# Inverse softmax sums spread by paired fp32 selectors, and sixteen bias products computed in a later stage

## What was changed

The selector constants become fp32 and lie in the first constant transfer (CF grows by 512 KB, CB shrinks by 512 KB). The four split operations are gone; TensorE reads the fp32 inverse sums RS directly, with a selector of 64 partitions, so that matmuls alternate between the upper and the lower 64 rows of the array. Sixteen of the 24 folds, those of the feed-forward layers, move into the first row blocks (lane 0, quad 0) of the long quantised attention, four after every second block, into another PSUM bank.

```diff
-FOLDS += [(f"l2_f1_{t}", "l2_b3") for t in range(2 * FT)] + [(f"l3_f1_{t}", "l3_b2") for t in range(2 * FT)]
+LATE_FOLDS = [(f"l2_f1_{t}", "l2_b3") for t in range(2 * FT)] + [(f"l3_f1_{t}", "l3_b2") for t in range(2 * FT)]
...
+    pick = np.zeros((P, 4, P), np.float32)
+    pick_pair = np.zeros((P, 4, P), np.float32)
+    for at in (0, 64):
+        for u in range(4):
+            pick[at + 16 * u, u] = 1.0
...
-    pick = np.zeros((P, 8, P), np.float32)
-    pick_pair = np.zeros((P, 8, P), np.float32)
-    for u in range(8):
-        at = 16 * u
-        pick[at:at + 3, u] = 1.0
...
+                    if a is A_A1 and l == 0 and quad[0] == 0 and (t, g) in a.row_groups[1::2]:
+                        late_folds(a.row_groups.index((t, g)) // 2, len(a.row_groups) // 2)
...
+            def late_folds(i, n):
+                if i == 0:
+                    claim([4], "f1_biased", ALL)
+                each_time = len(LATE_FOLDS) // n
+                for k in range(i * each_time, (i + 1) * each_time):
+                    weight, bias = LATE_FOLDS[k]
+                    mm(BANK[0][:, k:k + 1], fold_weight(weight), vec(bias), start=True, stop=True).then_inc(folds_done, 1)
...
+            def spread_pairs(r, picks, sums, k):
+
+                for i in range(2):
+                    for b in range(2):
+                        side, u = slice(64 * b, 64 * b + 64), sums[2 * b + i] % 4
+                        last = mm(r[:, 512 * b + i * S:512 * b + i * S + S], picks[side, u, :], RS[side, k, :], start=True, stop=True)
+                return last
...
-                    pe.wait_ge(*sig["split"].next("pe", l))
-                r = next_of_three("quantised", l)
-                for i in range(4):
-                    last = mm(r[:, i * S:i * S + S], pick[:, 2 * i + ch, :], SPLIT[:, k % 4, :], start=True, stop=True)
-                last.then_inc(*sig["spread"].one(l))
+                    pe.wait_ge(*sig["inverted"].next("pe", l))
+                spread_pairs(next_of_three("quantised", l), pick, [2 * i + ch for i in range(4)], k % 4).then_inc(*sig["spread"].one(l))
...
+                        if a is A_A1 and l == 0 and quad[0] == 0:
+                            first = VECTORS.index("l2_bf1_0")
+                            dve.wait_ge(folds_done, len(FOLDS) + 1 + len(LATE_FOLDS))
+                            v.tensor_tensor(F1B[:, :], VEC[:, first:first + 4 * FT], BANK[0][:, 0:4 * FT], ALU.add).then_inc(*sig["f1_biased"].one(ALL))
...
-            def split(l, k):
-
-
-                dve.wait_ge(*sig["inverse"].next("dve", l))
-                whole = RS[:, k, :]
-                v.tensor_copy(TOP[:, :], whole).then_inc(*sig["top"].one(l))
-                dve.wait_ge(*sig["top"].last())
-                v.scalar_tensor_tensor(out=LESS[:, :], in0=TOP[:, :], scalar=f["small"][:, 3:4], in1=whole,
-                                       op0=ALU.mult, op1=ALU.subtract).then_inc(*sig["top"].one(l))
-                dve.wait_ge(*sig["top"].last())
-                v.tensor_copy(NEXT[:, :], LESS[:, :]).then_inc(*sig["top"].one(l))
-                dve.wait_ge(*sig["top"].last())
-                v.scalar_tensor_tensor(out=SPLIT[:, k, :], in0=NEXT[:, :], scalar=f["small"][:, 4:5], in1=LESS[:, :],
-                                       op0=ALU.mult, op1=ALU.subtract).then_inc(*sig["split"].one(l))
...
-            derived(F1B[:, :], VEC[:, first:first + 4 * FT], FOLDED[:, len(FOLDS) - 4 * FT:len(FOLDS)])
```

More of the change, by code:

```diff
@@ L332, in constants @@
     ones_wide[64:, 16:] = 1.0
-    small = np.zeros((P, 6), np.float32)
+    pick = np.zeros((P, 4, P), np.float32)
[3 more added lines that the diff above has]
+            pick[at + 16 * u, u] = 1.0
+            pick_pair[at + 16 * u, u, :64] = 1.0
+            pick_pair[at + 16 * u + 8, u, 64:] = 1.0
+    small = np.zeros((P, 3), np.float32)
     small[:, 0], small[:, 1], small[:, 2] = 1e-5, 1e-30, 1e-6
-    small[:, 3], small[:, 4] = feature % 8 != 0, feature % 8 == 2
     f32 = np.concatenate([center, mean, heads16, key_scale, heads8, ones_self.reshape(P, -1), ones_half.reshape(P, -1),
-                          ones_pair.reshape(P, -1), ones_wide, small], 1)
+                          ones_pair.reshape(P, -1), ones_wide, small, pick.reshape(P, -1), pick_pair.reshape(P, -1)], 1)
     minus = np.zeros((P, 8, P), np.float32)
@@ L346, in constants @@
     tops = np.stack([64 * v + near[:, None] == feature[None] for v in range(2)], 1).astype(np.float32)
-    pick = np.zeros((P, 8, P), np.float32)
-    pick_pair = np.zeros((P, 8, P), np.float32)
-    for u in range(8):
-        at = 16 * u
-        pick[at:at + 3, u] = 1.0
-        pick_pair[at:at + 3, u, :64] = 1.0
-        pick_pair[at + 8:at + 11, u, 64:] = 1.0
     ends = ROWS - BIAS_AT
@@ L373, in constants @@
                           dist.reshape(P, -1), tops.reshape(P, -1),
-                          ends_q.reshape(P, -1), ends_k.reshape(P, -1), pick.reshape(P, -1), pick_pair.reshape(P, -1)], 1)
+                          ends_q.reshape(P, -1), ends_k.reshape(P, -1)], 1)
     return np.ascontiguousarray(f32), np.ascontiguousarray(b16)
 F32_PARTS = dict(center=P, mean=P, heads16=8, key_scale=P, heads8=4, ones_self=128, ones_half=64,
-                 ones_pair=64, ones_wide=32, small=6)
+                 ones_pair=64, ones_wide=32, small=3, pick=4 * P, pick_pair=4 * P)
 B16_PARTS = dict(eye=P, fill=P, minus=8 * P, minus_pair=4 * P, dist=2 * P, tops=2 * P,
-                 ends_q=QT * (ROWS - BIAS_AT), ends_k=QT * 16 * (ROWS - BIAS_AT), pick=8 * P, pick_pair=8 * P)
+                 ends_q=QT * (ROWS - BIAS_AT), ends_k=QT * 16 * (ROWS - BIAS_AT))
 W_AT = {n: i * D for i, n in enumerate(SQUARE)}
@@ L395 @@
 square square1 logvar dev rstd exp den_read den_log inverse levels gate kmb packed packed_q repacked staged high mid kq
-scaled grown carried spun gained given normed summed stream read queries kread qb kb klb km vb vread vq rowmax maxhi maxparts mt o top split
-quantised gated rest rest_k part u result derived taken""".split()
+scaled grown carried spun gained given normed summed stream read queries kread qb kb klb km vb vread vq rowmax maxhi maxparts mt o inverted
+quantised gated rest rest_k part u result derived taken f1_biased""".split()
 def build(nc, xT, ctxT, probsT, mask, maskT, weights, narrow, vectors, steps, biases, cf, cb, outT):
@@ L454, in build @@
         MT = sb("MT", [P, LANES, S], BF16)
[L455 to L458, removed]
         R1, R2, R3 = (sb(f"R{i}", [P, 8192]) for i in (1, 2, 3))
@@ L511, in build @@
         minus_pair = c["minus_pair"].rearrange("p (h k) -> p h k", h=4)
-        pick = c["pick"].rearrange("p (u k) -> p u k", u=8)
-        pick_pair = c["pick_pair"].rearrange("p (u k) -> p u k", u=8)
+        pick = f["pick"].rearrange("p (u k) -> p u k", u=4)
+        pick_pair = f["pick_pair"].rearrange("p (u k) -> p u k", u=4)
         ends_q = c["ends_q"].rearrange("p (t o c) -> p t o c", t=QT, o=1).broadcast_to([P, QT, 16, ROWS - BIAS_AT])
@@ L1091, in fours @@
             def fours(a, l):
-                pe.wait_ge(*sig["split"].next("pe", l))
+                pe.wait_ge(*sig["inverted"].next("pe", l))
                 for g in range(2):
[L1094 to L1097, removed]
+                    spread_pairs(ring("quantised", l), pick_pair, a.units[4 * g:4 * g + 4], l).then_inc(*sig["spread"].one(l))
                     if 2 * l + g >= 2:
@@ L1350, in cols, with inverse @@
                     fn(to, of, ACT.Exp, scale=scale_of(a, a.groups[gi])).then_inc(*sig["exp"].one(l))
-            def inverse(l, den, k, log):
+            def inverse(l, den, k, log, done):
                 act.wait_ge(*sig["den"].next("act", l))
@@ L1356, in inverse @@
                 act.wait_ge(*sig[log].next("act", l))
-                fn(RS[:, k, :], LV[:, k, :], ACT.Exp, scale=-1.0).then_inc(*sig["inverse"].one(l))
+                fn(RS[:, k, :], LV[:, k, :], ACT.Exp, scale=-1.0).then_inc(*sig[done].one(l))
             def sums(a, l):
-                inverse(l, BANK[l], l, "den_read" if a.quant else "den_log")
+                inverse(l, BANK[l], l, *(("den_read", "inverted") if a.quant else ("den_log", "inverse")))
             def self_keys(l):
@@ L1382, in invert @@
             def invert(a, k):
-                inverse(k // 2, BANK[0], k % 4, "den_read")
+                inverse(k // 2, BANK[0], k % 4, "den_read", "inverted")
             def convert(a, k, ch):
@@ L1401, in inner @@
                 r = ring()
+                if name == "l2" and quad[0] == 0 and l == g == 0:
+                    act.wait_ge(*sig["f1_biased"].next("act", ALL))
                 act.wait_ge(*sig["inner"].next("act", l))
@@ L1427, in _ @@
             for q in range(QUADS):
+                quad[0] = q
                 other_layers(e, q)
@@ L1698, in cols @@
                 skip(a.step)
-            def split(l, k):
-                dve.wait_ge(*sig["inverse"].next("dve", l))
-                whole = RS[:, k, :]
```

(16 more changed lines are left out.)

## The program it belongs to

```python
# layer 2, twice: self attention (256 keys), then attention to a context (64 keys), 16 heads
sim  = einsum('bhid,bhjd->bhij', _fq(q, dq, 128.0, 8), _fq(k, dk, 128.0, 8)) * SCALE
attn = softmax(sim, axis=-1)
out  = einsum('bhij,bhjd->bhid', _fq(attn, dw, 0.0, 8), _fq(v, dv, 128.0, 8))   # attn rounded to 8 bits
...
# feed-forward of layer 2 (layer 3 has one of the same size, with silu)
hg = _ln(x, ln3_g, ln3_b) @ ff_w1 + ff_b1       # ln3_b @ ff_w1 is folded into the bias by the kernel
a, g = split(hg, 2); x = (a * gelu(g)) @ ff_w2 + ff_b2 + x
```

## Where the time went without the edit

| what | value |
|---|---|
| median of three executions | 1205.66 us |
| profiled execution, its span | 1197.45 us, 1195.7 us |
| TensorE matmul, VectorE, ScalarE busy | 956.8, 603.8, 578.6 us |
| four split operations (lines 1705, 1707, 1710, 1712), 24 times each | medians 0.294, 0.484, 0.293, 0.483 us |
| multiply and round behind a spread, on the chain: long attention (line 1733), short (line 1753) | 2.19 us, 1.14 us |
| 363 to 410 us (long attention, quad 0): PE, DVE, ACT busy, granted clock | 30.95, 44.06, 31.10 us, 0.96 |
| 490 to 504 us (short attention, quad 0): PE, DVE, ACT busy, granted clock | 8.97, 12.14, 9.00 us, 0.76 |
| 78.4 to 90.4 us (folds, layer 0): PE, DVE busy, granted clock | 11.48, 4.10 us, 0.64 |
| first 14.06 us | the transfer of NW lands at 14.06; the work of TensorE and VectorE on the first weights starts at 10.01, when W lands, and ends at 13.76 |

### One profiled run, no edit

One profiled execution on the slowest core, in us unless ns is written; L12 is line 12 of the kernel. 1 busy time (PEld: TensorE's weight loads), 2 busy tenths in 40 slices (PEclk: granted clock), 3 DMA queues, 4 the chain that ended last, 5 costly groups with the idle time before them and its releaser, 6 DMA issues.

```text
span 1195.7 us, 19580 instructions
## 1 busy us (share of the span) xinstructions
PE 956.8 (80%) x8426; PEld 581.7 (49%) x8426; DVE 603.8 (50%) x1025; ACT 578.6 (48%) x1097; POOL 9.5 (1%) x16
## 2 busy tenths in 40 slices
PE   4989999999756656796799899946776688689897
PEld 3565455544523223375556474622334256566456
DVE  3353300105389977536821626288975754850523
ACT  2414233331646783645566252464786355557354
POOL 3000000000000000000000000000000000000000
PEclk9989999998869987798799998977888779789999
DMA  8100000000000000000000000000000000000000
GB/s 217 68 1 1 1 1 1 1 1 1 1 0 2 1 1 1 1 1 1 2 2 2 1 1 18 2 1 1 1 1 1 1 1 1 1 2 3 1 2 18
DMA packets 13445, 10.74 MB, mean 9 GB/s; under 512 B 11121, under 2 KB 12273, under 8 KB 12849
## 3 DMA queue, kind: packets, MB, share of 16 engines
q1 hardware_dynamic: 13360, 9.51, 2.8%
HBM read 8.46 MB, written 1.05 MB: 8 GB/s over the span
## 4 chain that ended last, share of the span: by engine, by line
PE 58%; DVE 28%; ACT 11%; issue 1%; DMA 1%; SPq 0%; DVEq 0%; ACTq 0%
DVE MX L1671 11%; PE BANKS L985 10%; PE BANKS L1175 7%; PE RING L1161 5%; PE RING L1112 4%; PE RING L953 4%; DVE R L1733 3%; PE RING L898 3%; PE BANKS L675 2%; PE RING L682 2%; PE BANKS L1126 2%; ACT R L1390 2%; PE RING L842 2%; PE BANKS L677 2%; ACT R L1376 2%; PE RING L937 1%
## 5 line engine op out<-in xcount | busy, mean ns | idle before, releaser
L1671 DVE TENSOR_REDUCE MX<-RING 128x4 f32<-128x1024 f32 (+2 forms) x176 | 200.7, 1170 | 33.0 <-PE RING L842 16.1
L1350 ACT ACTIVATE R<-RING 128x1024 f32<-128x1024 f32 (+1 forms) x112 | 104.4, 960 | 186.4 <-PE RING L958 158.8
L898 PE MATMUL RING<-R,Q 64*128 64x512 f32 (+2 forms) x320 | 81.1, 569 | 56.6 <-DVE MX L1671 43.3
L1720 DVE TENSOR_TENSOR ON<-BANKS,RS 128x256 f32<-128x256 f32 x32 | 13.6, 425 | 186.4 <-ACT RS L1357 186.4
L985 PE MATMUL BANKS<-R 128*32 128x256 f32 (+1 forms) x1152 | 84.5, 372 | 17.1 <-ACT R L1390 11.8
L1175 PE MATMUL BANKS<-CB 128*128 128x512 bf16 x250 | 97.4, 389 | 0.0
L953 PE MATMUL RING<-Q,R 64*128 64x256 f32 (+1 forms) x552 | 86.3, 368 | 8.4 <-DVE MX L1671 4.0
L1424 ACT ACTIVATE HALVES<-RING 64x8 f32<-64x8 f32 x255 | 43.4, 170 | 99.2 <-PE RING L1161 99.2
L1161 PEld LDWEIGHTS RING<-HALVES,NW 64*64 64x64 f32 x510 | 47.9, 131 | 59.7 <-ACT HALVES L1424 58.8
L1376 ACT ACTIVATE R<-RING,QSC 128x1024 f32<-128x1024 f32 x42 | 46.5, 1108 | 54.0 <-PE RING L958 53.8
L1161 PE MATMUL RING<-HALVES,NW 64*64 64x8 f32 x510 | 70.9, 210 | 0.0
(11 more groups left out here) (240 smaller groups left out, 1629.0 us busy)
## 6 DMA issues: line engine op xcount, KB each, us to landing
W<-in_weights SPq DMA_DIRECT2D x1, 1920.0 KB, 7.6
CB<-in_cb SPq DMA_DIRECT2D x1, 1224.0 KB, 8.5
XS<-in_xT SPq DMA_DIRECT2D x1, 1024.0 KB, 5.7
R<-in_maskT SPq DMA_DIRECT2D x2, 512.0 KB, 8.0
out<-XS SPq DMA_DIRECT2D x8, 128.0 KB, 2.0
W<-in_weights SPq DMA_DIRECT2D x1, 768.0 KB, 9.4
CX<-in_ctxT SPq DMA_DIRECT2D x2, 256.0 KB, 3.7
R<-in_mask SPq DMA_DIRECT2D x1, 512.0 KB, 5.4
```

The costliest lines, as they stand in the source:

```text
L898: last = mm(dst, q[side, t * P:(t + 1) * P], km[side, g * 512:g * 512 + n], start=True, stop=not a.mask)
L1350: fn(to, of, ACT.Exp, scale=scale_of(a, a.groups[gi])).then_inc(*sig["exp"].one(l))
L1671: v.tensor_reduce(dst, src, AX.X, ALU.max).then_inc(*sig["rowmax"].one(l))
```

## Measured

Faster: a run takes 1.1% less time than it did.

The changed kernel takes 1191.77 us (median of four executions, 1184.89 to 1194.74) against 1204.88 us: a ratio of 0.9893, 95% interval 0.9866 to 0.9921, or 13 us.

A forecast was written before the change was run, and what follows sets the result against it. VectorE was taken to bound the long quantised attention, TensorE the folds of layer 0. The terms -10 - 3 - 5.4 - 3 + 1.5 gave about -20 us: 1186 us, 8 times in 10 between 1170 and 1201.

The forecast's parts named there:

- the largest term: Long quantised attention: splits leave VectorE's chain, five steps a quad at 1.05 us net, about 5 us a quad, 10 gained.
- The price of fp32: Spread of the inverse sums: four fp32 products take about 0.86 us, 0.4 us more than four bf16 ones, at full clock.
- The folds: Layer 0: two thirds of the folds' 8.2 us on the chain go, 5.4 us gained; their new place is free.
- The short attention and the clock behind: Short attention gains 1.5 us a quad, 3 in all; fewer slow matmuls behind may return 3 us more.
- The start: First constant transfer: CF lands 512 KB later, so the first layer starts some 1.5 us later.
- The rival: Both quantised attentions: half-clock fp32 spread makes TensorE the bound, 0.9 us on 48 spreads, 1229 us; slower by over 2%: 0.04.

## Afterwards

### Why the time fell inside the range, and the largest term failed

The prediction was 1186 us, 20 us less, between 1170 and 1201; the time was 1191.77 us, 13 us less by the ratio, inside the range, and the call of "within 2%" held. But its largest term, 10 of the 20 us, did not come. The other four terms (3, 5.4 and 3 us gained, 1.5 lost) make 9.9 us; that the time still fell inside owes nothing to the term for the long attention, and to that extent it is luck.

**What made the kernel faster.** Two things. The new spread alone gave 8 us (ratio 0.9934), and by the traces of the whole change it gave them behind the long attention: from there to the first GELU both quads together take 133.08 us in place of 139.85. The split of the last lane (491.16 to 492.82 us before) no longer stands ahead of the short attention's multiplies, and TensorE has the full clock in the dense products behind them (1.00 granted, before 0.83 and 0.77). With the four operations put back on VectorE, unread, the kernel took 1205.36 us and this stretch 140.24 us: it is their leaving that paid here. Moving sixteen bias products out of layer 0, where TensorE was the bound, gave 3 to 5 us alone. The start gave back 1.8 us.

**The long attention: predicted -10 us, measured +2.1.** This is the step that failed. It said that a split (VectorE's four operations on an inverse sum) of 1.66 us leaves the chain in five steps a quad and that 0.6 us of each is lost to a dearer spread and to VectorE's waits. That the splits stood on the chain was right (five of the eight in quad 0, six in quad 1). But they hid two things, and both came out when they went:

- The spread, TensorE's four products that lay the inverse sums over the partitions. It was put at 0.86 us at full clock, from two fp32 products of 64 rows in 0.43 us; on the chain it takes 1.15 us, where the bf16 one took 0.45. That price is paid again at the second spread of a step, which takes the same buffer as the first and waits until VectorE has emptied it (375.44 to 376.60 us, behind a multiply that ended at 375.40). Made one-pass by rounding to bf16, the spread took 0.41 us and the long attentions fell from 229.66 to 219.64 us.
- A PSUM buffer, which the prediction did not see at all. The first spread writes the buffer that ScalarE's second exponential of the step reads, and that exponential stands behind the inverse sum in ScalarE's order: 1.01 us and 0.14 more before the spread may start. The split, 1.66 us long, had covered this. With the spread one place earlier in the order, in a buffer that a row maximum had freed long before, it started 0.05 us behind the inverse sum and the long attentions fell to 220.59 us.

So the multiply starts 2.32 us behind the inverse sum (370.78 to 373.10), and before 2.82 us (375.63 to 378.45, with the split and a row maximum in between): 0.5 us a step gained, not 1.05. The rest of the step grew by more: from one first multiply to the next the mean of three steps is 12.44 us (360.99 to 398.31), before 11.58 (366.65 to 401.39). There the second spread and the blocks behind both spreads start later on TensorE; the granted clock of these three steps was also lower, 0.86 in place of 0.95, and these two parts were not taken apart. VectorE's wait ahead of the multiplies rose from 7.7 to 39.4 us, more than the 26.6 us of splits that went. That its work had stopped being the bound shows when the splits are put back, unread: VectorE worked 22.6 us more in the long attentions and they took 230.08 us in place of 229.66. The Trainium skill, in "Perfetto Trace Analysis", section "Identifying Performance Opportunities", says that the same gap repeated on the engine that should be saturated can mean that there is not enough PSUM for the next tile. VectorE's repeated wait ahead of its multiplies (39.4 us in 26 of the 32, and 30.2 us with the spread moved ahead) agrees with it in part, if "not enough" is read as "the wrong one of three": the early spread needs no more buffers.

**The price of fp32.** The prediction took it from an fp32 pair of 64 rows and 256 columns that takes 0.43 us in a dense stretch of the chain; a bf16 pair beside it takes 0.11. The Trainium skill, "FP8 and Floating Point Precision", section "TensorE Precision Notes", has four passes for true fp32; the two rows, four to one, agree. What was left out is what a product costs when nothing overlaps it: 1.15 us from the start of the four to the start of the multiply, against 0.86 by the dense rows. A row inside a dense stretch prices a product that others overlap, and a spread that VectorE waits for is paid from its start to its end. Which part of the 0.29 us is the weights and which the way from the last pass to VectorE was not taken apart.

**The folds: predicted -5.4 us, measured -3 to -5 alone.** The bound (TensorE) and the new place (17.25 us of row maxima before and after) were right. What was not foreseen is the price of the wait that the move adds: ScalarE loads its function table behind it, and the first GELU of quad 0 starts 1.3 us later (3.38 us behind the start of its products in place of 2.04). How much the stage gains hangs on the clock: with the same instructions it took 35.84 us at a granted clock of 0.95 and 41.00 at 0.79.

**The short attention and the clock behind: predicted -3 and -3 us, measured -6.8 to the first GELU.** Both terms came. The two short attentions took 36.65 and 36.66 us in place of 38.02 and 37.82, 2.5 us less. The products from their end to the next normalisation took 8.49 us each in place of 10.18 and 11.06, 4.3 us less; they had a granted clock of 1.00 after, the full 2.4 GHz, and of 0.83 and 0.77 before. The late GELU took 1.3 us back, and as much was gained ahead of the short attentions. Another 3.1 us lie in all stages behind, at a clock up by 0.01 to 0.02; why the clock differs there stays open.

**The start: predicted +1.5 us, measured +1.8**; over five traces with the longer transfer the first centring products start at 16.37 to 17.21 us, and at 15.39 and 15.90 in the two without. Layer 0 of quad 0 took 2.4 us more in this trace, where the granted clock between 32 and 40 us was 0.57, so mostly the lower of its two levels (0.87 before).

**The rival**, a slower kernel of 1229 us because the spread runs at half clock and TensorE becomes the bound, did not come about: the granted clock of the long attentions was 0.85 and 0.86, before 0.86 and 0.80. One spread does stand on the chain at a lower clock, 1.67 us at 390.14 (0.60 granted), as long as the rival had it. Its core was nearer to the truth than the forecast's term, though: in the long attention VectorE does wait for TensorE.

### What to carry to other kernels

Before counting the time of an operation that goes from a chain, look for what else would have released the same consumer, and when: here a buffer rotation and a longer product stood just behind the split, and the stage gave nothing until one of them went too. Price a product that another engine waits for by its whole length, from first pass to first read, and not by its share in a dense stream. And when buffers rotate over several users, check who held the buffer last: one swap in the order of two calls shortened the long attentions by 9.1 us, though the time of the whole kernel did not show it clear of its noise.

### What the runs showed that was not expected

Stages with the same instructions differ by several microseconds from kernel to kernel, with the granted clock: the stage of the folds took 35.84 to 41.00 us (0.95 to 0.79), and the stretch from the first GELU of quad 0 to the long attention of quad 1 275.8 to 280.0 us (0.96 to 0.93). A gain of a stage read from one pair of traces is therefore uncertain by as much; running each half of the change by itself told the two apart here.

Two edits that shorten the same chain do not add up: the one-pass spread gave 10.0 us in the long attentions, the early spread 9.1, and both together again 10.0 (219.68 us), with ScalarE on the chain and a granted clock of 0.77 and 0.79.
